# Order of routing, vertical sums and the last Wo product at the end of the attention phase of a fused attention and expert kernel

## The chip, the cores and the metric

One core of one Trainium2 chip. The metric is the device time of one execution in microseconds (us). Three executions of the kernel before are shown, and one profiled execution, on which every reading of the trace rests.

## What is computed

The input is x, 8 batches of 512 x 512 in float32. Each batch goes through an attention block and then an expert block, both with a residual. Cut to what matters:

```
# attention block, for each batch of 8
h  = einsum('ct,cd->dt', x, weights[subject])            # one weight matrix picked per batch
xx = shift(h) - h
v, k, r, g = [(h + xx * maa_p) @ Wp.T  for four p]       # g through gelu
y  = chunked linear attention over 16 heads of 32, with per-head decay, state carried over chunks
x  = x + (groupnorm(y) * ln_w + ln_b) * g @ Wo.T         # "Wo product" and residual
# expert block, on y := x
du = zX * lap_x(y) + zY * lap_y(y) + zR * y * (1 - y)    # Laplacian, reflecting edges
logits = du @ Wr + br                                    # 8 experts
gate, idx = max, argmax of softmax(logits)
pos  = cumsum over all 4096 tokens of one_hot(idx)       # token dropped if pos >= 512
out  = gate * (relu(gate * du @ W1[idx] + b1[idx]) @ W2[idx] + b2[idx])
x    = x + out
```

The cumulative sum runs over all batches in order, so batch b is routed after batch b - 1.

## The kernel before, in words

There are five engines, each with an instruction stream written out by hand. They meet in semaphores only (`wait_ge`, `then_inc`). TensorE (PE) multiplies, ScalarE (ACT) copies out of PSUM and takes exponentials, VectorE (DVE) does the elementwise work and the routing, GpSimd (POOL) does some additions and the scatters, and SyncE's queue (SP) starts the other transfers. Each engine's stream is a sequence of ten bodies, `body(b)` for b = 0 to 9, and then a loop over the eight experts.

A body b with b below 8 computes the four projections of batch b (`project`) and then its attention in four chunks of 128 tokens: `scores`, `mask` on VectorE, `k_decay`, `from_scores`, `from_state`, `squares`, `variance`, `deviation`, `normalize`, `z_high` and `z_low`. It also carries the tail of the batch before (norm of the last chunks, `output_product`, `residual`) and the expert input of batch b - 2 (Laplacian, transposes of du, logits, routing, scatter), spread between the projections. Every product of two float32 matrices in the projections, in Wo and in the experts is done as three products of a high and a low part (`split_product`, lines 485 to 487). PSUM has eight banks, called LOW[0..3] and HIGH[0..3].

The Laplacian of a batch is made row tile by row tile. GpSimd adds the rows above and below (`vertical`, line 1594), ScalarE forms y(1 - y)'s factor (`lap_factor`, line 947), and VectorE does five steps per tile (`laplacian`, lines 1200 to 1208), of which the last (line 1208) needs GpSimd's sum. The last batch has a form of its own: `residual` and `laplacian_row` for each of four row tiles (lines 1237 and 1217 to 1222), then `laplacian_sum` four times (line 1229), which adds GpSimd's four sums. A residual is taken as soon as its Wo block has left TensorE.

Routing is `du_transpose` (line 550; `du_transpose_last`, line 564, for the last batch) on TensorE, `du_evac` (line 964) on ScalarE, `logits` (line 578) on TensorE, `router` part 0 on VectorE up to the counts per expert (lines 1263 to 1287), `prefix` (lines 588 and 589) on TensorE, `router_exp` (line 968) on ScalarE, and `router` part 1 (lines 1292 to 1322) on VectorE. Part 1 scales du by the gate (line 1297), adds the running bases and writes the slots (line 1318), for which it waits until the scatter before has landed. GpSimd's `scatter` (line 1625) waits for the end of part 1 and issues four indirect transfers into the table `slots`.

At the end of the attention phase things stand as follows. Batch 6 is "before last", batch 7 is "last". Body 7 holds the attention of batch 7, and in it GpSimd has, in this order, two decays of batch 7 (`r_decay`, line 1606), the scatter of batch 5, two vertical sums of batch 6, the third decay, and the other two sums. VectorE has the four chunks of masks, and behind each chunk one tile of the Laplacian of batch 6. Body 8 has no projection. It holds the last norm of batch 7, transposes, logits, routing and scatter of batch 6, Wo of batch 7 (`output_product`) and the Laplacian of batch 7. Body 9 has logits, routing and scatter of batch 7. The expert weights of the first two experts are loaded meanwhile and split into a high part on ScalarE (`w_high`, line 869) and a low part on VectorE (`w_low`, line 1356). When the last scatter has landed, SyncE loads the rows of the first expert (line 372), TensorE transposes them (line 792), and the expert loop runs.

The lines that set the order of body 8 on TensorE are

```
variance(b - 1, KT - 1)
du_transpose(b - 2, 0); du_transpose(b - 2, 1); logits(b - 2, 0); ...; logits(b - 2, 3)
prefix(b - 2)
output_product(b - 1)
du_transpose_last(b - 1)
```

and `du_transpose(6, k)` has two banks, so a transpose k >= 2 waits for ScalarE's copy of k - 2.

## Time and profile before

| | |
|---|---|
| median of 3 executions | 1092.33 us (1091.39 to 1097.08) |
| profiled execution, its own time | 1093.02 us |
| its span in the trace | 1090.9 us |
| TensorE busy | 973.0 us, 89% of the span |
| VectorE busy | 721.6 us, 66% |
| ScalarE busy | 502.0 us, 46% |
| GpSimd busy | 186.9 us, 17% |
| mean granted clock of TensorE | 0.957 of 2.4 GHz |

The busy shares in 40 slices of 27.3 us each; a digit is tenths of the slice, and PEclk is the clock that TensorE was granted, in tenths of 2.4 GHz:

```profile
PE   6889999989999999999999999999668389999992
DVE  2775853793888489577938884894697645575641
PEclk9899999999999999999999999999787589999997
```

Times in the text are microseconds from the start of the span. Slices 28 to 31 are the stretch from 764 to 873 us, where the attention phase ends.

### The profile page before, as it was taken

The page shows a single profiled execution, that of the slowest core. Times are in us where ns is not written, and L with a number is a line of the kernel's source. Part 1 is how long each engine was busy: PE and PEld are TensorE (multiplying, and loading weights), DVE is VectorE, ACT ScalarE, POOL GpSimd, SP SyncE. Part 2 cuts the span into 40 slices and gives each one's busy share as a digit, 9 for nine tenths or more (in the row PEclk, how much of TensorE's full clock was granted, in tenths as well). Part 3 has the DMA queues.
Part 4 walks back from the last instruction along what each step waited for, and adds up shares of the span by engine and source line. Part 5 has one row for each costly group of instructions (what it writes and reads, how often), then busy time and mean ns, then how long its engine had stood idle before and what let it go on. Part 6 is the DMA issues. An engine that isn't in the chain of part 4 may idle for free.

```text
span 1090.9 us, 18290 instructions
## 1 busy us (share of the span) xinstructions
PE 973.0 (89%) x7232; PEld 732.9 (67%) x7232; DVE 721.6 (66%) x1413; ACT 502.0 (46%) x807; POOL 186.9 (17%) x134
## 2 busy tenths in 40 slices
PE   6889999989999999999999999999668389999992
PEld 2665786668667767766775677677446278888882
DVE  2775853793888489577938884894697645575641
ACT  3754742663375347337623743573361144444520
POOL 0003010110210031021101101210312203343522
PEclk9899999999999999999999999999787589999997
DMA  7018303002301410230032014102511274758643
GB/s 267 21 38 341 127 1 137 1 1 99 116 1 39 136 41 1 78 136 2 1 118 96 1 40 136 40 1 97 194 40 58 81 248 88 241 125 251 109 56 38
DMA packets 38978, 99.32 MB, mean 91 GB/s; under 512 B 5890, under 2 KB 6146, under 8 KB 34802
## 3 DMA queue, kind: packets, MB, share of 16 engines
q1 hardware_dynamic: 30034, 70.82, 18.8%
q0 software_dynamic: 8864, 27.40, 10.2%
q8 instruction: 55, 0.90, 0.3%
q14 instruction: 25, 0.20, 0.1%
HBM read 58.23 MB, written 35.78 MB: 86 GB/s over the span
## 4 chain that ended last, share of the span: by engine, by line
PE 64%; DVE 14%; ACT 9%; issue 5%; DMA 4%; POOL 1%; SPq 1%; ACTq 0%; DVEq 0%; POOLq 0%
PE bank L485 14%; PE bank L487 14%; PE bank L486 14%; PE bank L494 8%; DMA xw<-in_wcond 3%; PE bank L578 3%; PE bank L610 2%; PE bank L669 2%; PE bank L655 2%; DVE mixed_even L1175 2%; DVE mix_lo L1181 2%; ACT mix_hi L889 2%; ACT mixed_even L879 1%; PE bank L792 1%; DVE mixed_odd L1175 1%
## 5 line engine op out<-in xcount | busy, mean ns | idle before, releaser
L485 PE MATMUL bank<-mix_hi,p_hi 128*128 128x512 f32 x384 | 157.1, 409 | 20.8 <-ACT kr L928 11.6
L487 PE MATMUL bank<-mix_hi,p_lo 128*128 128x512 f32 x384 | 150.8, 393 | 0.0
L486 PE MATMUL bank<-mix_lo,p_hi 128*128 128x512 f32 x384 | 150.4, 392 | 0.0
L494 PE MATMUL bank<-xw 128*128 128x512 f32 x224 | 104.8, 605 | 4.5 <-DMA xw<-in_wcond 4.5
L485 PEld LDWEIGHTS bank<-mix_hi,p_hi 128*128 128x128 f32 x384 | 72.6, 189 | 43.0 <-issue 14.8
L1328 DVE TENSOR_TENSOR att<-bank,decay 128x512 f32<-128x512 f32 x128 | 81.3, 681 | 22.3 <-PE bank L610 18.0
L1670 POOL DMA_INDIRECT out_rows<-res,tok_i x32 | 68.7, 2145 | 141.9 <-DVE res L1545 134.6
L1594 POOL TENSOR_TENSOR att<-x1h 128x512 f32<-128x512 f32 x28 | 43.9, 1579 | 250.0 <-DVE du L1208 158.4
L487 PEld LDWEIGHTS bank<-mix_hi,p_lo 128*128 128x128 f32 x384 | 72.5, 189 | 15.9
L486 PEld LDWEIGHTS bank<-mix_lo,p_hi 128*128 128x128 f32 x384 | 72.6, 189 | 12.7
L1606 POOL TENSOR_TENSOR rdec<-kr,rpow 128x512 f32<-128x512 f32 x24 | 31.3, 1329 | 288.7 <-ACT zt L924 199.2
L494 PEld LDWEIGHTS bank<-xw 128*128 128x128 f32 x224 | 39.7, 189 | 51.3 <-issue 41.0
L1181 DVE TENSOR_TENSOR mix_lo<-mixed_odd,mix_hi 128x512 fp32r<-128x512 f32 x64 | 57.9, 905 | 14.9 <-ACT mix_hi L889 14.9
L889 ACT ACTIVATE mix_hi<-mixed_even 128x512 fp32r<-128x512 f32 x64 | 40.4, 631 | 52.9 <-DVE mixed_even L1175 26.4
L879 ACT ACTIVATE mixed_even<-hs,maa_not 128x512 f32<-128x512 f32 x64 | 46.0, 718 | 40.1 <-DVE mix_lo L1181 39.9
L1175 DVE SCALAR_TENSOR_TENSOR mixed_even<-hs,maa_sb,mixed_even 128x512 f32<-128x512 f32 x64 | 52.7, 824 | 15.3 <-ACT mixed_even L879 15.2
L964 ACT ACTIVATE rdec<-bank 128x512 f32<-128x512 f32 x28 | 16.6, 597 | 97.8 <-PE bank L550 97.8
L1263 DVE TENSOR_TENSOR lg<-bank,rb_sb 128x32 f32<-128x32 f32 x8 | 1.5, 192 | 89.6 <-PE bank L578 89.6
L485 PE MATMUL bank<-wo_hi,z_hi 128*128 128x512 f32 x128 | 52.2, 408 | 9.0 <-issue 9.0
L485 PE MATMUL bank<-p_hi,mix_hi 128*128 128x512 f32 x128 | 54.4, 425 | 5.7 <-DVE mix_lo L1181 5.7
L1374 DVE SCALAR_TENSOR_TENSOR zt<-yc,lnwb,zt 128x128 f32<-128x128 f32 x128 | 55.1, 493 | 0.0
L1175 DVE SCALAR_TENSOR_TENSOR mixed_odd<-hs,maa_sb,mixed_odd 128x512 f32<-128x512 f32 x64 | 53.9, 843 | 1.0
(182 smaller groups left out, 2196.4 us busy)
## 6 DMA issues: line engine op xcount, KB each, us to landing
w_raw<-in_w SPq DMA_DIRECT2D x16, 1024.0 KB, 10.7
slots<-du POOLq DMA_DIRECT2D x8, 1032.0 KB
rows_sb<-slots SPq DMA_DIRECT2D x8, 1032.0 KB, 4.8
xw<-in_x SPq DMA_DIRECT2D x32, 256.0 KB, 2.9
xw<-in_wcond SPq DMA_DIRECT2D x32, 256.0 KB, 3.6
x1h<-in_x SPq DMA_DIRECT2D x8, 1024.0 KB, 5.0
out_rows<-x1h SPq DMA_DIRECT2D x8, 1024.0 KB, 6.2
x1h<-x1h SPq DMA_DIRECT2D x16, 224.0 KB, 4.2
```

Source lines behind the costliest of these rows:

```text
L485: pe.matmul(dst, lhs_hi, rhs_hi, start=start, stop=False)
L486: pe.matmul(dst, lhs_hi, rhs_lo, start=False, stop=False)
L487: return pe.matmul(dst, lhs_lo, rhs_hi, start=False, stop=stop)
L494: last = pe.matmul(dst[:], xw[:, 0, r, m * P:(m + 1) * P], xw[:, 1, r, :], start=r == 0, stop=r == KT - 1)
L879: act.activation(mixed[t % 2][:], hs[:, tt, 1:T + 1], ACT.Copy, scale=maa_not[:, p, tt:tt + 1]).then_inc(s_scaled, 1)
L889: act.activation(mix_hi[:, t % RING, :], mixed[t % 2][:], ACT.Copy).then_inc(s_mhi, 1)
L1175: dve.scalar_tensor_tensor(m, hs[:, tt, 0:T], maa_sb[:, p, tt:tt + 1], m, ALU.mult, ALU.add).then_inc(s_mixed, 1)
L1181: dve.tensor_tensor(mix_lo[:, t % RING, :], mixed[t % 2][:], mix_hi[:, t % RING, :].bitcast(F32), ALU.subtract).then_inc(s_mix, 1)
L1328: dve.tensor_tensor(att[:, i, :], HIGH[i][:], decay[:, i, :, :].rearrange("p h q -> p (h q)"), ALU.mult).then_inc(s_mask, 1)
L1374: dve.scalar_tensor_tensor(z_chunk(zt, c)[:, g], yc[:, c % 2, g * P:(g + 1) * P].rearrange("p (q r) -> p r q", r=KT), lnwb[:, 1, g:g + 1], ...
L1594: pool.tensor_tensor(lv_of(b)[:, n if is_last(b) else n % 2, :], x1h[:, r, :], x1h[:, r + 2, :], ALU.add).then_inc(s_lv, 1)
L1670: pool.indirect_dma_start(out, bass.IndirectOffsetOnAxis(tok_i[:, e, r:r + 1], 0), res[:, e, r, :], None, compute_op=ALU.add).then_inc(s_a ...
```

## The change

It touches the last bodies only:

- GpSimd, body 7: the first two vertical sums of batch 6 come ahead of the scatter of batch 5. Body 8: the four vertical sums of batch 7 come ahead of the scatter of batch 6.
- TensorE, body 8: all four transposes of batch 6, each in a bank of its own, then all four logits, then Wo, then the prefix product of batch 6.
- ScalarE, body 8: the copies of the transposes of batch 6 stand ahead of z_high(7, 2); the exponentials of its routing stand behind the first lap_factor of batch 7. The copies go to the memory of r (`kr[:, 1]`), for batch 6 and 7, where they went to `rdec` and `xw`. The two w_high of expert 1 move from the last chunk of body 7 to the end of body 8.
- VectorE, body 8: w_low(0, 0) goes out of the norm of batch 7; routing part 0 of batch 6 stands behind the last z_low, and part 1 behind the sums of batch 7. Body 9: w_low(0, 0), then both parts of the routing of batch 7, then a wait for all scatters, then w_low(0, 1) and w_low(1, 0).

```diff
--- before.py
+++ after.py
@@ -327,7 +327,7 @@
             return lq_alt if is_before_last(b) else sq[:] if is_last(b) else lq
 
         def dut_of(b, k):
-            return xw_flat[:, k * D:(k + 1) * D] if is_last(b) else dut[:, k % 2, :]
+            return kr[:, 1, k, :] if is_last(b) or is_before_last(b) else dut[:, k % 2, :]
 
         def rows_of(b):
             return LAST_ROWS if is_last(b) else range(KT)
@@ -336,13 +336,15 @@
             return isinstance(b.reg, int) and b.reg + b.off == B - 1
 
         def transpose_bank(b, k):
-            return LOW[k] if is_last(b) else LOW[2 + k % 2] if is_before_last(b) else HIGH[k % 2]
+            if is_before_last(b):
+                return (LOW[2], LOW[3], HIGH[0], HIGH[1])[k]
+            return LOW[k] if is_last(b) else HIGH[k % 2]
 
         def logit_bank(b):
-            return HIGH[0] if is_last(b) else HIGH[3] if is_before_last(b) else HIGH[2]
+            return HIGH[0] if is_last(b) else LOW[0] if is_before_last(b) else HIGH[2]
 
         def prefix_bank(b):
-            return HIGH[1] if is_last(b) else LOW[3] if is_before_last(b) else LOW[1]
+            return HIGH[1] if is_last(b) else HIGH[3] if is_before_last(b) else LOW[1]
 
         def is_before_last(b):
 
@@ -525,8 +527,6 @@
                         pe.wait_ge(s_pev, nxt.at(16, 4 * PV_ + r + 1))
                     else:
                         pe.wait_ge(s_mask, b.at(16, 16))
-                        if r == KT - 1:
-                            pe.wait_ge(s_rt, (b - 1).at(NR, RT_BANK))
                     for k in range(KT):
                         rows_r = slice(r * P, (r + 1) * P)
                         last = split_product(HIGH[r][:], z_hi[:, k, rows_r], z_lo[:, k, rows_r], wo_hi[:, k, :],
@@ -537,13 +537,15 @@
 
                 if k == 0:
                     pe.wait_ge(s_lap, b.at(20, 20))
-                if k >= 2:
-                    pe.wait_ge(s_dev, b.at(4, k - 1))
-                elif is_before_last(b):
+                if is_before_last(b):
                     if k == 0:
                         pe.wait_ge(s_st, (b + 1).at(5, 5))
+                    elif k == 1:
+                        pe.wait_ge(s_pev, (b + 1).at(16, 16))
                     else:
-                        pe.wait_ge(s_pev, (b + 1).at(16, 16))
+                        pe.wait_ge(s_mask, (b + 1).at(16, 16))
+                elif k >= 2:
+                    pe.wait_ge(s_dev, b.at(4, k - 1))
                 else:
                     pe.wait_ge(s_x1, (b + 1).at(4, k + 1))
                 for r in range(KT):
@@ -558,9 +560,7 @@
                     for k in range(KT):
                         if n == 0 and k == 0:
                             pe.wait_ge(s_sd, b.at(4, 4))
-                        if n == 0 and k == 2:
-                            pe.wait_ge(s_dev, (b - 1).at(4, 4))
-                            pe.wait_ge(s_rt, (b - 1).at(NR, RT_PREFIX))
+                            pe.wait_ge(s_rt, (b - 1).at(NR, RT_BANK))
                         last = pe.transpose(transpose_bank(b, k)[:, r * P:(r + 1) * P], du[:, r, k * P:(k + 1) * P], ident)
                         if n == KT - 1:
                             last.then_inc(s_dtr, 1)
@@ -569,7 +569,7 @@
 
                 if k == 0:
                     if is_before_last(b):
-                        pe.wait_ge(s_mask, (b + 1).at(16, 16))
+                        pe.wait_ge(s_sd, (b + 1).at(4, 3))
                     elif not is_last(b):
                         pe.wait_ge(s_x1, (b + 1).at(4, 3))
                     pe.wait_ge(s_cst2, n_cst2)
@@ -585,6 +585,8 @@
                 pe.wait_ge(s_rt, b.at(NR, RT_COUNT))
                 if (b + 2).exists():
                     pe.wait_ge(s_pev, (b + 2).at(16, 4 * PG_ + 2))
+                elif is_before_last(b):
+                    pe.wait_ge(s_x1, (b + 1).at(4, 1))
                 pe.matmul(prefix_bank(b)[:, 0:E], tri, cnt[:], start=True, stop=False, skip_group_check=True)
                 pe.matmul(prefix_bank(b)[:, E:2 * E], ones[:], cnt[:], start=False, stop=True,
                           skip_group_check=True).then_inc(s_pre, 1)
@@ -721,18 +723,14 @@
                     project(b, PR_, LOW, free_r)
                 elif is_last(b - 1):
                     variance(b - 1, KT - 1)
-                    du_transpose(b - 2, 0)
-                    du_transpose(b - 2, 1)
-                    logits(b - 2, 0)
-                    du_transpose(b - 2, 2)
-                    logits(b - 2, 1)
-                    du_transpose(b - 2, 3)
-                    logits(b - 2, 2)
-                    logits(b - 2, 3)
-                    prefix(b - 2)
+                    for k in range(KT):
+                        du_transpose(b - 2, k)
+                    for k in range(KT):
+                        logits(b - 2, k)
                 if (b - 1).exists():
                     output_product(b - 1)
                 if is_last(b - 1):
+                    prefix(b - 2)
                     du_transpose_last(b - 1)
                 if b.exists():
                     project(b, PG_, LOW, free_g, between_g)
@@ -957,8 +955,9 @@
                 for k in range(KT):
                     act.wait_ge(s_dtr, b.at(4, k + 1))
                     if is_last(b):
-                        if k == 0:
-                            act.wait_ge(s_scat, 64 * (B - 1) + N_ZERO)
+                        act.wait_ge(s_log, (b - 1).at(4, k + 1))
+                    elif is_before_last(b):
+                        act.wait_ge(s_pv, 16 * B)
                     elif k >= 2:
                         act.wait_ge(s_log, b.at(4, k - 1))
                     act.activation(dut_of(b, k), transpose_bank(b, k)[:], ACT.Copy).then_inc(s_dev, 1)
@@ -1004,9 +1003,10 @@
                     mix_high(b, 9)
                 if before:
                     z_high(b - 1, 1)
-                    z_high(b - 1, 2)
                 if is_last(b - 1):
                     du_evac(b - 2)
+                if before:
+                    z_high(b - 1, 2)
                 if now:
                     h_scaled(b, 10)
                     h_scaled(b, 11)
@@ -1039,10 +1039,13 @@
                 if lap:
                     router_exp(b - 2)
                 if is_last(b - 1):
+                    lap_factor(b - 1, 0)
                     router_exp(b - 2)
-                    for n in range(KT):
+                    for n in range(1, KT):
                         lap_factor(b - 1, n)
                     top_edge(b - 1)
+                    w_high(Step(0, 0), 1, 0)
+                    w_high(Step(0, 0), 1, 1)
                 if is_last(b - 2):
                     du_evac(b - 2)
                     router_exp(b - 2)
@@ -1068,9 +1071,9 @@
                         deviation(b, c - 1)
                     if is_last(b):
                         lap_factor(b - 1, c)
-                        if c >= 2:
-                            w_high(Step(0, 0), c - 2, 0)
-                            w_high(Step(0, 0), c - 2, 1)
+                        if c == 2:
+                            w_high(Step(0, 0), 0, 0)
+                            w_high(Step(0, 0), 0, 1)
                     if c == KT - 1:
                         squares(b, c)
 
@@ -1402,14 +1405,9 @@
                     mixed_tile(b, 9)
                     mixed_low(b, 8)
                     mixed_low(b, 9)
-                if is_last(b - 1):
-                    dve.wait_ge(s_pv, 16 * B)
-                    w_low(Step(0, 0), 0, 0)
                 if before:
                     z_low(b - 1, 1)
                     normalize(b - 1, KT - 1)
-                if is_last(b - 1):
-                    router(b - 2, 0)
                 if now:
                     mixed_tile(b, 10)
                     mixed_tile(b, 11)
@@ -1451,17 +1449,22 @@
                     dve.wait_ge(s_proj, 16 * B)
                     dve.memset(du_alt[:, :, META_TOKEN + 1:EW], 0.0).then_inc(s_init, 1)
                 if is_last(b - 1):
-                    router(b - 2, 1)
+                    router(b - 2, 0)
+                    dve.wait_ge(s_scat, 64 * (B - 2) + N_ZERO)
                     for n in range(KT):
                         residual(b - 1, (n,))
                         laplacian_row(b - 1, n)
                     for n in range(KT):
                         laplacian_sum(b - 1, n)
+                    router(b - 2, 1)
                 if is_last(b - 2):
+                    dve.wait_ge(s_pv, 16 * B)
+                    w_low(Step(0, 0), 0, 0)
+                    router(b - 2, 0)
+                    router(b - 2, 1)
+                    dve.wait_ge(s_scat, 64 * B + N_ZERO)
                     w_low(Step(0, 0), 0, 1)
                     w_low(Step(0, 0), 1, 0)
-                    router(b - 2, 0)
-                    router(b - 2, 1)
                 if not now:
                     return
                 for c in range(KT):
@@ -1638,20 +1641,20 @@
                 if now and not before:
                     store_zeros()
                 if is_last(b - 1):
-                    scatter(b - 2)
                     for n in range(KT):
                         vertical(b - 1, n)
+                    scatter(b - 2)
                 if is_last(b - 2):
                     scatter(b - 2)
                 if not now:
                     return
                 r_decay(b, 1)
                 r_decay(b, 2)
-                if lap:
-                    scatter(b - 2)
                 if is_last(b):
                     vertical(b - 1, 0)
                     vertical(b - 1, 1)
+                if lap:
+                    scatter(b - 2)
                 r_decay(b, 3)
                 if is_last(b):
                     vertical(b - 1, 2)
```

## Rows read from the trace of the kernel before

**Rows 1.** Chain of waits, 766 to 880 us: start, duration, what.

```profile
778.96 1.24 POOL slots L1625
...
829.31 0.76 PE bank L485
...
868.68 2.73 DMA slots<-du,slot_i
...
876.96 3.65 PE bank L792 x16
```

**Rows 2.** Timeline of VectorE, 766 to 812 us: start, duration, what, idle before.

```profile
766.67 0.19 DVE L1263 TENSOR_TENSOR lg<-bank,rb_sb 128x32 f32<-128x32 f32 x1 [14.10 <-PE bank L578]
...
768.03 1.30 DVE L1269 TENSOR_TENSOR lg<-lg,rs 128x32 f32<-128x32 f32 x1
...
769.36 0.19 DVE L1271 TENSOR_TENSOR lg<-lg,cst 128x32 f32<-128x32 f32 x1
...
785.49 1.67 DVE L1208 SCALAR_TENSOR_TENSOR xw<-hs,zs 128x512 f32<-128x512 f32 x1 [5.29 <-POOL hs L1594]
...
810.92 0.75 DVE L1208 SCALAR_TENSOR_TENSOR xw<-hs,zs 128x512 f32<-128x512 f32 x1
```

**Rows 3.** Timeline of GpSimd, two decays, and the last scatter of batch 6.

```profile
766.77 2.51 POOL L1606 TENSOR_TENSOR rdec<-kr,rpow 128x512 f32<-128x512 f32 x2 [33.19 <-ACT zt L924]
...
837.89 0.96 POOL L1625 DMA_INDIRECT slots<-xw,slot_i  x1 [0.31 <-issue]
```

**Rows 4.** Timeline of VectorE, norm of batch 7, 812 to 830 us.

```profile
815.89 2.28 DVE L1356 TENSOR_TENSOR w_lo<-w_raw,w_hi 128x2048 fp32r<-128x2048 f32 x1
...
819.74 1.49 DVE L1374 SCALAR_TENSOR_TENSOR zt<-yc,lnwb,zt 128x128 f32<-128x128 f32 x4
...
827.92 1.28 DVE L1362 TENSOR_TENSOR z_lo<-zt,z_hi 128x512 fp32r<-128x512 f32 x2
```

**Rows 5.** Timeline of ScalarE, one z_high and the copies for batch 7.

```profile
813.97 0.61 ACT L1093 ACTIVATE z_hi<-zt 128x512 fp32r<-128x512 f32 x1
...
853.37 2.06 ACT L964 ACTIVATE xw<-bank 128x512 f32<-128x512 f32 x4 [7.02 <-PE bank L564]
```

**Rows 6.** Timeline of TensorE, transposes and logits of batches 6 and 7.

```profile
812.08 1.04 PE L550 MATMUL bank<-cst,xw 128*128 128x128 f32 x8
...
817.27 1.84 PE L578 MATMUL bank<-rw_sb,rdec 128*128 128x8 f32 x8 [4.15 <-ACT rdec L964]
...
854.11 3.86 PE L578 MATMUL bank<-rw_sb,xw 128*128 128x8 f32 x32
```

**Rows 7.** Timeline of VectorE, first residual to the end of routing, batch 7.

```profile
834.49 0.69 DVE L1237 TENSOR_TENSOR x1h<-bank,x1h 128x512 f32<-128x512 f32 x1 [1.49 <-PE bank L487]
...
849.49 2.74 DVE L1229 SCALAR_TENSOR_TENSOR du<-att,zs,du 128x512 f32<-128x512 f32 x4
...
858.01 0.19 DVE L1263 TENSOR_TENSOR lg<-bank,rb_sb 128x32 f32<-128x32 f32 x1 [1.38 <-PE bank L578]
...
860.17 0.18 DVE L1292 TENSOR_REDUCE rs<-lg 128x4 f32<-128x32 f32 x1
...
863.59 0.16 DVE L1318 TENSOR_TENSOR slot_i<-rs,trash 128x4 int32<-128x4 f32 x1
...
863.87 0.17 DVE L1322 TENSOR_SCALAR trash<-trash 128x4 f32<-128x4 f32 x1
```

**Rows 8.** Windows: stretch, busy us by engine, granted clock, DMA share, GB/s.

```profile
core 0: us, PE busy (x) PEld busy (x) DVE busy (x) ACT busy (x) POOL busy (x), PEclk, DMA share, GB/s
817.00:829.00 12.00, 9.48 (x44) 9.32 (x44) 7.26 (x26) 2.55 (x6) 0.00 (x0) 0.50 0.00 0
829.00:833.50 4.50, 4.19 (x10) 3.35 (x11) 3.72 (x19) 0.00 (x0) 0.00 (x0) 0.50 0.00 0
833.50:843.00 9.50, 9.26 (x39) 7.10 (x38) 8.25 (x14) 2.45 (x3) 5.85 (x5) 0.98 0.45 160
854.00:857.50 3.50, 3.39 (x30) 3.42 (x31) 2.63 (x2) 1.44 (x3) 0.00 (x0) 0.96 0.02 5
857.50:858.00 0.50, 0.47 (x4) 0.38 (x3) 0.00 (x0) 0.00 (x0) 0.00 (x0) 0.68 0.00 0
```

## The prediction

> **What bounds the kernel now.** I read the engine shares in 40 slices first: TensorE is at 0.9 nearly everywhere, except between 767 and 877 us, where the last batch ends and the experts have not begun. All that the diff touches lies there, so the other 980 us stay. Then I followed the chain of waits through that stretch [rows 1]. It goes from GpSimd's scatters of batch 5 to a vertical sum behind them, into VectorE's work, through the transposes, logits and routing of batch 6 to the last Wo product, which starts at 829.31, and over the last scatter (the last transfer lands at 868.68 + 2.73 = 871.41) to the first expert transpose at 876.96.
>
> The timelines of VectorE and GpSimd show the first stall [rows 2]: the last step of the first Laplacian row of batch 6 starts at 785.49 after 5.29 us of idle time, so VectorE was ready for it at 780.20; GpSimd only then gives it the vertical sum. It ends at 787.16. The masks of batch 7 stand behind it on VectorE. From there VectorE has hardly a gap until 811.67, when the Laplacian of batch 6 is through [rows 2]. The second stall is the order in the body after the last: TensorE runs transposes and logits of batch 6 in turn with ScalarE's copies, low in the clock, then waits for VectorE's counts, and only then starts Wo.
>
> **Part 1, vertical sums ahead of the scatters (batch 6, in the last batch's body).** GpSimd ends its two decays at 766.77 + 2.51 = 769.28 [rows 3]. The two sums take some 1.25 each (two decays took 2.51), so they are done at 771.8, beside VectorE's routing of batch 5. Their cover is GpSimd's idle time up to 778.96. Removed: the idle 5.29 and what L1208 took over its usual 0.75 (the row at 810.92), 1.67 - 0.75 = 0.92, together 6.2 us. Added: a GpSimd addition can hold up a VectorE operation that reads two tensors in SBUF. L1269 took 1.30 beside a decay, where L1271, of the same size, took 0.19 free of it [rows 2, 3]. Two more such additions are two more holds, of 0 to 1.25 each. I take 1.0 each, near L1269's 1.1: -6.2 + 2.0 = **-4.2 us**, at everything up to 811.67. It moves the scatters of batch 5 by 2 us too. The third decay follows them and is asked for only by the next step of the recurrence, which shifts by -4.2 and not by less: 786 for the scatters' end, 787 for the decay's input. In the Trainium skill, page "SBUF — State Buffer", section "Who interferes with whom", a VectorE instruction with two SBUF inputs contends with a GpSimd instruction that reads SBUF; by it both holds are whole and the gain would be 3.7.
>
> **Part 2, w_low(0,0) out of the norm of batch 7.** VectorE's second norm ends at 819.74 + 1.49 = 821.23; the weight subtraction at 815.89, 2.28 long, stood before it, of which 2.2 go, since an instruction's row overlaps the next by some 0.1 [rows 4]. Norm end: 821.2 - 2.2 - 4.2 = 814.8. The last z_high (0.6) and z_low (some 0.7, half of the 1.28 for two, with its start-up [rows 4]) follow: **816.2** for all four z_low.
>
> **Part 3, all transposes, then all logits of batch 6, in banks of their own.** The Laplacian ends at 807.5. Eight transposes took 1.04 at 812.08 [rows 6], so sixteen take 2.1: done by 810 at that clock, by 812 at half of it. ScalarE ends z_high(1) at 813.97 + 0.61 - 4.2 = 810.4, and then copies four in 2.06, as it did for batch 7 [rows 5]: 812.5, and z_high(2), which now stands behind, is out at 813.1, ahead of its use at 814.8, so this move costs nothing. Logits start at 811.0. Each quarter takes 0.97 in the row of batch 7 (3.86 for four) and 1.84 in that of batch 6 at the low clock [rows 6]: 814.9 to 818.4. I take about 816, since the clock will probably fall on the way. Wo then waits for z_low: **816.3 against 829.31**, -13.0, of which 4.2 is part 1.
>
> **Part 4, Wo ahead of its routing.** Routing part 0 takes 2.2 us (858.01 to 860.17 for batch 7 [rows 7]). It now runs beside Wo's first block, 816.3 to 818.5; the first residual needs that block. Before, the block took 834.49 - 829.31 = 5.2 [rows 1, 7], most of it at the low clock. The granted clock was 1.2 GHz (0.50) from 817 to 829 and on to 833.5, with ten products of 0.42, and rose with them (0.98 from 833.5, 39 products of 0.24). From 854 to 857.5 TensorE ran nothing but logits at 2.4 GHz, busy all the time, and it fell to 1.2 GHz right there, at 857.5 to 858 [rows 8]. As it fell behind a stretch of logits alone there, I let Wo start at 1.2 GHz again: first residual at 821.5, still -13.0. From there to the first vertical addition of batch 7, 849.49 - 834.49 = 15.0 of VectorE work stays, GpSimd's sums with it. The last scatter of batch 6 used to be issued by 837.89 + 0.96 = 838.85 [rows 3], before GpSimd's first sum could start (it waits for the third residual, two rows of some 3 us after 834.49), so moving them frees nothing. Wo's 36 other products take 8.6 at 0.24, so the prefix product, now behind them on TensorE, is done by 832, and is asked for at 839. The wait of VectorE for the scatters of batch 5 (landed by about 790) ended long ago, by the 7.4 us worked out below.
>
> **Part 5, behind the sums.** Before: sums from 849.49, 2.74; routing of batch 7 begins at 858.01 [rows 7], 5.8 later, for logits. Now VectorE does in that gap: routing part 1 of batch 6 (860.17 to 863.87 + 0.17, 3.9 [rows 7]) and w_low(0,0), 2.2: 6.1, which is 0.3 more than the logits take. **+0.3.** Scatters of batch 6 then start behind part 1. For batch 7 it is 871.41 - 864.04 = 7.4 from the end of that part to landing [rows 1, 7]; here VectorE writes the new slots 2.2 + 5.6 (863.59 - 858.01) = 7.8 after the same point and must wait for that landing: 0.4 us of slack, no cost, but little to lose. ScalarE's two w_high(1, ...), bounded by 2.28 each as VectorE takes for that size [rows 4], stand behind the top edge, which needs the last residual, near 832; they end by 837, and the first copy of batch 7 is due at 853.37 - 13.0 = 840.4 [rows 5]. The two w_low behind the last landing take 4.6, less than the 5.6 from that landing to the first expert transpose [rows 1], which stay, so they are covered; without that cover they would cost up to 4.6.
>
> **The sum.** -4.2 - 8.8 + 0.3 = -12.7, with 0.2 for a GpSimd scatter held now and then (the one at 778.96 took 1.24 [rows 1], the one at 837.89 took 0.96): **-12.5 us**. The profiled execution has a span of 1090.9 and its own time is 1093.02; it becomes 1080.5. The median of the runs is 1092.33, 0.7 below it, so I predict 1079.8. About 0.5% (5.5 us) is what a measurement of this kernel can tell from no change.
>
> **Rivals.**
> (a) The clock stays at 2.4 GHz from the transposes into Wo. For: TensorE has no idle gap like the 4.15 us ahead of the logits at 817.27 [rows 6]. Against: the fall behind the logits of batch 7. Wo's first block would take 12 x 0.24 = 2.9 and not 5.2: -2.3, 1077.5. Chance 0.17.
> (b) It is low from the first logits on, for batch 6, and for batch 7 too: 818.4 instead of 816.3, +2.1, and 4 x (1.84 - 0.97) = +3.5 on batch 7: 1085.4 with both, 1082 to 1083.3 with one. Chance 0.18.
> (c) The scatters of batch 6 now run beside w_low(0,0) and the routing of batch 7. If the 2.28 us subtraction keeps GpSimd from writing descriptors, the landing moves by up to 2.2, and 0.4 of that is slack: +1.8, 1081.6. Against: the scatter at 837.89, beside VectorE's residual and Laplacian rows, took 0.96, less than the 1.24 at 778.96. Chance 0.1. The same section of "SBUF — State Buffer" in the Trainium skill says that two-port operations on VectorE block GpSimd, which names the four scalings of the routing rather than the subtraction.
> (d) The first stall doesn't go, as the two sums wait for a halo or for the mixing and so stand before the scatters for long. The gain of part 1 is lost: 1084.0. Against: VectorE was idle for 14.10 us before 766.67 [rows 2], so mixing was over. Chance 0.03.
> (e) Slower. Wo starts behind logits alone, and the clock stays at 1.2 GHz, through Wo and into the experts. Each 128x512 product costs 0.42 for 0.24, +0.18. The gain is gone after 70 such products beyond the first twelve, and it is slower by 0.5% from 100 on; through the 36 left of Wo and the 96 of the first expert it is 132 x 0.18 = +24: 1104. Against: before, ten products brought the clock back [rows 8]. Chance 0.02.
>
> **How the numbers follow.** My forecast, -12.5, has 0.5. Range: the lower end is (a) with the holds of part 1 at nothing: 1079.8 - 2.3 - 2.0 = 1075.5; the upper one (b) with (c) in part: 1086.0. Faster by over 0.5% is all but (e) and a part of (b), (c) and (d) together: 0.93. Same 0.04, slower 0.03.
>
> **What would show it.** L1208's first execution for batch 6 without a wait for GpSimd, near 782; L1269 and its neighbours stretched by 2 us; Wo's first product near 816, with the last z_low as what released it; the first rows of Wo at 0.43; VectorE without a gap between the last sums and the routing of batch 7; first expert transpose near 864. Wrong: Wo released by logits instead, a gap before L1318 for a scatter, or a stretch outside 767 to 877 that moves.

## The result and the profile after

The changed kernel takes 1081.71 us (median of 4, 1081.16 to 1082.41) against 1091.86 for the kernel before (4 runs). The ratio is 0.9902, with a 95% interval of 0.9877 to 0.9928: faster by 1.0%. The forecast was 1079.8 us, a change of -12.5 us; measured are -10.2 in the medians and -11.2 in the spans of the two profiled executions (1090.9 to 1079.7).

Line numbers have moved by up to three: 485 is 487, 1208 is 1211, 1269 and 1271 are 1272 and 1274, 1318 is 1321, 1625 is 1628. The timeline of VectorE in body 7, to be held against [rows 2]:

```profile
767.27 0.19 DVE L1266 TENSOR_TENSOR lg<-bank,rb_sb 128x32 f32<-128x32 f32 x1 [14.09 <-PE bank L578]
...
769.96 1.19 DVE L1274 TENSOR_TENSOR lg<-lg,cst 128x32 f32<-128x32 f32 x1
771.18 0.19 DVE L1276 TENSOR_REDUCE rs<-lg 128x4 f32<-128x32 f32 x1
771.41 0.96 DVE L1278 TENSOR_TENSOR lg<-lg,rs 128x32 f32<-128x32 f32 x1
...
782.60 0.75 DVE L1211 SCALAR_TENSOR_TENSOR xw<-hs,zs 128x512 f32<-128x512 f32 x1
```

and that of GpSimd:

```profile
769.83 2.49 POOL L1597 TENSOR_TENSOR hs<-x1h 128x512 f32<-128x512 f32 x2
```

The stall of 5.29 us is gone, and two small operations of 0.19 us have become 1.19 and 0.96 us, each beside one of GpSimd's two sums. The reduction between them kept its 0.19.

TensorE around Wo, to be held against [rows 6] and the start of Wo in [rows 1]:

```profile
808.24 1.91 PE L552 MATMUL bank<-cst,xw 128*128 128x128 f32 x16
811.37 3.71 PE L578 MATMUL bank<-rw_sb,kr 128*128 128x8 f32 x32 [1.22 <-ACT kr L963]
816.69 0.76 PE L487 MATMUL bank<-wo_hi,z_hi 128*128 128x512 f32 x1 [1.61 <-issue]
```

and the clock there (busy us by engine, then granted clock, DMA share, GB/s), against [rows 8]:

```profile
811.30:815.00 3.70, 3.63 (x32) 3.65 (x32) 3.70 (x12) 1.91 (x4) 0.00 (x0) 1.00 0.19 78
816.70:822.00 5.30, 5.30 (x13) 4.14 (x14) 1.85 (x13) 0.00 (x0) 0.00 (x0) 0.50 0.00 0
822.30:830.00 7.70, 7.70 (x35) 6.21 (x34) 7.36 (x13) 2.56 (x4) 0.95 (x1) 1.00 0.12 34
```

In this execution all logits of batch 6 ran at 2.4 GHz. Then TensorE was idle for 1.61 us. The trace names no releaser for Wo's start at 816.69; the last z_low, which Wo waits for, ended at 815.12 + 1.47 = 816.59 (the first line of the next view). Wo began at 1.2 GHz, with 13 products in 5.3 us.

VectorE from the first residual to the slots of batch 7, against [rows 7]:

```profile
815.12 1.47 DVE L1365 TENSOR_TENSOR z_lo<-zt,z_hi 128x512 fp32r<-128x512 f32 x2
...
822.28 0.69 DVE L1240 TENSOR_TENSOR x1h<-bank,x1h 128x512 f32<-128x512 f32 x1 [3.54 <-PE bank L489]
...
837.30 2.74 DVE L1232 SCALAR_TENSOR_TENSOR du<-att,zs,du 128x512 f32<-128x512 f32 x4
...
843.74 2.29 DVE L1359 TENSOR_TENSOR w_lo<-w_raw,w_hi 128x2048 fp32r<-128x2048 f32 x1
845.96 0.19 DVE L1266 TENSOR_TENSOR lg<-bank,rb_sb 128x32 f32<-128x32 f32 x1
...
852.92 0.16 DVE L1321 TENSOR_TENSOR slot_i<-rs,trash 128x4 int32<-128x4 f32 x1 [1.20 <-DMA slots<-xw,slot_i]
```

and GpSimd's first two scatters of batch 6, against the last one in [rows 3]:

```profile
844.64 2.25 POOL L1628 DMA_INDIRECT slots<-xw,slot_i  x1 [7.93 <-DVE trash L1325]
847.20 0.97 POOL L1628 DMA_INDIRECT slots<-xw,slot_i  x1 [0.31 <-issue]
```

This is the new wait. The first scatter lasts until 846.89, which is 0.86 behind the end of the weight subtraction at 846.03, about one ordinary issue, and VectorE stands for 1.20 us before it may write new slots. The chain of waits names the transfer, and ends as before:

```profile
849.74 3.10 DMA slots<-xw,slot_i
...
857.98 2.73 DMA slots<-du,slot_i
...
866.24 3.65 PE bank L790 x16
```

**Where the 11.2 us are.** Cut the trace by rows of VectorE and TensorE: start of the routing of batch 5 (L1263, now L1266), end of the Laplacian of batch 6, start of Wo, first residual, first sum of batch 7, start of its routing, first expert transpose. The whole of it is called the stretch below.

| us | to Laplacian end | to Wo | to residual | to sums | to routing 7 | to experts | stretch |
|---|---|---|---|---|---|---|---|
| before | 45.00 | 17.64 | 5.18 | 15.00 | 8.52 | 18.95 | 110.29 |
| changed | 40.56 | 8.86 | 5.59 | 15.02 | 8.66 | 20.28 | 98.97 |
| difference | -4.44 | -8.78 | +0.41 | +0.02 | +0.14 | +1.33 | -11.32 |

The rest of the difference of the spans is +0.6 ahead of the stretch and -0.5 behind it. What lies ahead is touched by e7, e8 and e11 alone (the decays of batches 2 to 6), yet it differs by up to 5.5 us between profiled executions (the routing of batch 5 began between 763.5 and 769.0); what lies behind took 212.5 to 214.8. So the experiments are read by the stretch, and the whole times only show the sum.

### The profile page after: what moved, and what is told of

It reads as the page before. It is cut to its first block, busy times and chain, and to the rows that moved or that the text cites. A ratio compares the mean times of both kernels' runs of the same rounds, so it can differ in the third digit from the quotient of the medians.

```text
span 1079.7 us, 18295 instructions
## 1 busy us (share of the span) xinstructions
PE 970.0 (90%) x7232; PEld 730.5 (68%) x7232; DVE 722.5 (67%) x1413; ACT 501.7 (46%) x807; POOL 188.1 (17%) x134
## 3 DMA queue, kind: packets, MB, share of 16 engines
q0 software_dynamic: 8864, 27.40, 10.2%
## 4 chain that ended last, share of the span: by engine, by line
PE 64%; DVE 15%; ACT 9%; issue 5%; DMA 4%; SPq 1%; POOL 1%; ACTq 0%; DVEq 0%; POOLq 0%
PE bank L487 15%; PE bank L489 14%; PE bank L488 14%; PE bank L496 8%; DMA xw<-in_wcond 3%; PE bank L612 2%; PE bank L671 2%; PE bank L578 2%; PE bank L657 2%; DVE mixed_even L1178 2%; DVE mix_lo L1184 2%; ACT mix_hi L887 2%; ACT mixed_even L877 1%; PE bank L790 1%; DVE mixed_odd L1178 1%
## 5 line engine op out<-in xcount | busy, mean ns | idle before, releaser
L963 ACT ACTIVATE rdec<-bank 128x512 f32<-128x512 f32 x24 | 14.3, 598 | 93.5 <-PE bank L552 93.5
L1266 DVE TENSOR_TENSOR lg<-bank,rb_sb 128x32 f32<-128x32 f32 x8 | 1.5, 191 | 84.0 <-PE bank L578 84.0
L1359 DVE TENSOR_TENSOR w_lo<-w_raw,w_hi 128x2048 fp32r<-128x2048 f32 x16 | 36.5, 2287 | 25.4 <-ACT w_hi L867 18.1
```

The lines of the kernel that those rows point to most:

```text
L1359: dve.tensor_tensor(w_lo[:, e, w, :, :], w_raw[:, e, w, :, :], w_hi[:, e, w, :, :].bitcast(F32), ALU.subtract).then_inc(s_wlo, 1)
```

## The experiments

The runs share a chip in groups of four. The ratios are to runs of the kernel before beside them.

| run | time, us | ratio (95%) | to Lapl. | to Wo | to resid. | to rout. 7 from sums | to experts | stretch |
|---|---|---|---|---|---|---|---|---|
| e1 | 1084.24 | 0.9931 (0.9911-0.9952) | 45.03 | 8.87 | 4.99 | 8.65 | 20.25 | 102.81 |
| e2 | 1088.96 | 0.9971 (0.9950-0.9991) | 40.63 | 17.75 | 5.33 | 8.52 | 18.89 | 106.13 |
| e3 | 1079.16 | 0.9888 (0.9853-0.9923) | 40.64 | 8.87 | 4.79 | 8.87 | 18.93 | 97.13 |
| e4 | 1081.02 | 0.9893 (0.9862-0.9924) | 41.16 | 11.06 | 5.47 | 8.57 | 19.31 | 100.59 |
| e5 | 1081.72 | 0.9886 (0.9844-0.9928) | 40.66 | 11.87 | 3.96 | 11.62 | 19.31 | 102.44 |
| e6 | 1079.19 | 0.9878 (0.9841-0.9915) | 38.90 | 9.50 | 5.55 | 8.65 | 20.47 | 98.09 |
| e7 | 1078.39 | 0.9876 (0.9847-0.9905) | 38.03 | 9.76 | 4.71 | 8.84 | 19.99 | 96.36 |
| e8 | 1074.19 | 0.9832 (0.9800-0.9864) | 37.93 | 9.19 | 4.51 | 9.07 | 19.09 | 94.82 |
| e9 | 1082.66 | 0.9914 (0.9892-0.9937) | 40.58 | 10.40 | 4.86 | 8.85 | 20.16 | 99.89 |
| e10 | 1081.78 | 0.9906 (0.9883-0.9928) | 40.68 | 10.18 | 5.61 | 8.66 | 20.35 | 100.52 |
| e11 | 1075.61 | 0.9849 (0.9825-0.9874) | 37.96 | 8.88 | 4.90 | 8.75 | 19.00 | 94.51 |
| e12 | 1082.70 | 0.9908 (0.9890-0.9926) | 41.15 | 8.88 | 4.81 | 8.86 | 20.08 | 98.81 |

Residual to sums is 15.02 to 15.04 in all of them and is left out.

**e1: part 1 undone.**

```diff
-                if is_last(b):
-                    vertical(b - 1, 0)
-                    vertical(b - 1, 1)
                 if lap:
                     scatter(b - 2)
+                if is_last(b):
+                    vertical(b - 1, 0)
+                    vertical(b - 1, 1)
```

> The changed kernel with the two sums of batch 6 behind the scatter of batch 5 again (part 1 undone). My theory: the first wait comes back whole, VectorE's routing of batch 5 loses its two holds (about 1.8 us), and all that follows shifts: +4.4 us against the changed kernel, span near 1084.1, and last step of the first Laplacian row of batch 6 idle for 5.3 us before it. Rival: later stages have slack enough (the body after the last is bounded by something of its own), then less than +2.

The first segment went from 40.56 back to 45.03, +4.47, as expected. The stretch rose by 3.84 only, because Wo's first block took 4.99 and not 5.59 there. That block lay between 4.5 and 5.6 in every run but e5, and by 0.8 apart in two executions of the same kernel (e12), so 0.6 of a single stretch can't be put down to a variant. The span expected (1084.1) was missed by 4, since this execution reached the routing of batch 5 at 764.6 already.

**e2: the kernel before, with part 1 alone** (the reverse of the same edit).

> The kernel before with part 1 alone. My theory: the parts add up, -4.4 us against the kernel before (span near 1086.5), Wo still starts behind the counts of batch 6. Rival: parts overlap, as Wo waits for the routing anyway and the logits meet a low clock: less than -2.

Stretch -4.16, first segment -4.37, and nothing changed behind it (17.75 to Wo). The parts add up.

**e3: w_low(0,0) into the gap before the first residual.**

```diff
                 if is_last(b - 1):
                     router(b - 2, 0)
+                    dve.wait_ge(s_pv, 16 * B)
+                    w_low(Step(0, 0), 0, 0)
...
                 if is_last(b - 2):
-                    dve.wait_ge(s_pv, 16 * B)
-                    w_low(Step(0, 0), 0, 0)
```

> The changed kernel with w_low(0,0) moved from between the two routings into VectorE's idle time of 3.5 us ahead of the first residual. My theory: the weight subtraction is what held GpSimd's first scatter of batch 6 (2.25 us for 0.96), so this scatter takes about 1.0 again, the wait of 1.2 us ahead of the slots of batch 7 goes, and the time falls by 1.3 us (span near 1078.3). The routing of batch 7 starts when its logits are out, at the same time as now. Rival 1: what held the scatter is not the subtraction (start-up of the descriptors or the store of batch 7): it stays at 2.2 us, no gain. Rival 2: the first residual comes later by the subtraction, +2.

The timeline of GpSimd for the first of these scatters in this run:

```profile
840.15 1.00 POOL L1628 DMA_INDIRECT slots<-xw,slot_i  x1 [7.93 <-DVE trash L1325]
```

and that of VectorE:

```profile
814.97 2.29 DVE L1359 TENSOR_TENSOR w_lo<-w_raw,w_hi 128x2048 fp32r<-128x2048 f32 x1
817.78 0.69 DVE L1240 TENSOR_TENSOR x1h<-bank,x1h 128x512 f32<-128x512 f32 x1 [0.52 <-PE bank L489]
...
841.68 0.19 DVE L1266 TENSOR_TENSOR lg<-bank,rb_sb 128x32 f32<-128x32 f32 x1 [2.35 <-PE bank L578]
...
847.28 0.16 DVE L1321 TENSOR_TENSOR slot_i<-rs,trash 128x4 int32<-128x4 f32 x1
```

The scatter is back at 1.00, L1321 has no wait, and the last segment is 18.93, -1.35. The subtraction fits the gap with 0.52 left. Both rivals fall. The stretch fell by 1.84; the rest of that is a shorter first block of Wo (4.79) less 0.21 at the routing of batch 7.

**e4: w_low(0,0) back inside the norm** (the same call in front of the last `normalize`, as in the kernel before).

> The changed kernel with w_low(0,0) back inside the norm of batch 7 (part 2 undone). My theory: last z_low and Wo's start 2.2 us later, and with them the first residual; the scatter of batch 6 is not held, which gives 1.3 back: +0.9 us in all. Rival: Wo's start is set by logits or by the clock rather than by z_low, then Wo starts as now and the time falls by 1.3.

To Wo +2.20, exactly the term of part 2. Scatter 0.99, and 0.97 of the last segment came back. A wait of 0.35 stayed ahead of the slots, since the logits of batch 7 were out 0.3 sooner after the sums than in e3 (8.57 for 8.87). It ends on the last transfer, in the chain of waits of this run:

```profile
850.66 3.19 DMA slots<-xw,slot_i
```

No scatter was held here, and the landing at 853.85 still came 7.85 after the end of routing part 1 (846.00). The stretch is 1.62 longer and not 0.9: 0.6 of that came in the first segment, which the edit does not touch and which e12 shows at 41.15 as well.

**e5: fillers against the fall of the clock.**

```diff
                     for k in range(KT):
                         du_transpose(b - 2, k)
+                    filler(5)
                     for k in range(KT):
                         logits(b - 2, k)
+                        filler(2)
```

where `filler(n)` issues n products of `wo_hi` with itself into HIGH[2].

> The changed kernel with thirteen extra products of 128x512 into a bank that nobody reads (HIGH[2], which Wo overwrites later): five between the transposes and the logits of batch 6 and two behind each quarter of the logits. My theory: it is the little work of this stretch that lets the granted clock fall ahead of Wo. With the fillers Wo starts at 2.4 GHz, its first block takes 2.9 us instead of 5.6 (4.8 to 5.6 in the runs so far), and the stretch from the routing of batch 5 to the first expert transpose falls from 199.0 to about 196.5 us. The fillers' own 3.1 us lie in TensorE's two gaps (1.2 and 1.6 us) but for some 0.3. Rival: the clock falls all the same, then the stretch is the same or up to 0.5 longer.

(The "199.0" and the figures after it in this and the next expectation are a slip of 100 in the subtraction; the stretch of the changed kernel is 99.0, and 196.5 and 197.2 stand for 96.5 and 97.2.) TensorE's transposes of batch 6 and then windows of this run, with columns as above:

```profile
809.52 2.59 PE L552 MATMUL bank<-cst,xw 128*128 128x128 f32 x16
...
811.80:818.00 6.20, 6.20 (x45) 5.72 (x44) 5.11 (x14) 2.93 (x6) 0.00 (x0) 0.98 0.01 3
818.00:819.00 1.00, 1.00 (x4) 0.90 (x5) 0.51 (x4) 0.00 (x0) 0.00 (x0) 0.50 0.00 0
```

TensorE was busy without a gap and the clock still fell to 1.2 GHz just before 818, in the last quarter of the logits, when eleven of the thirteen fillers had run. The expected gain did not come. Wo started 3.0 later after the Laplacian, and the fillers alone don't explain that: the transposes, which stand ahead of the first filler, ran at 1.2 GHz here (2.59 for 1.91), and in e8, where they did not, the same fillers moved Wo by 0.3 against e11. Wo's first block was short, 3.96, as the clock was back at 2.4 GHz from 821 on. This profiled execution was also the slowest of the run's four (1084.80, the others from 1076.78). It shows half of rival (b) of the prediction: the logits of batch 7 took 6.97, where the changed kernel has 4.00, all at 1.2 GHz,

```profile
842.83 6.97 PE L578 MATMUL bank<-rw_sb,kr 128*128 128x8 f32 x32
```

and the segment that they bound grew from 8.66 to 11.62. Whether the fillers had a part in that is not shown; in e8, with the same fillers, these logits took 4.42. Whether denser fillers would hold the clock was not tried.

**e6: sums behind routing part 0.**

```diff
                 if is_last(b):
+                    pool.wait_ge(s_rt, (b - 2).at(NR, 14))
                     vertical(b - 1, 0)
                     vertical(b - 1, 1)
```

> The changed kernel with GpSimd's first two sums of batch 6 held until VectorE has done routing part 0 of batch 5 (fourteenth step), so that they run beside the masks, which read PSUM. My theory: the 1.76 us that VectorE lost between the start of this routing and the first mask (5.86 us in the changed kernel, 4.10 in the one before) were two holds by GpSimd's additions; they go, 5.86 becomes 4.1, and the stretch to the first expert transpose falls by 1.8, to 197.2 us. Rival: the holds move to the masks or to the state's step behind them, and nothing is gained.

```profile
768.71 0.19 DVE L1274 TENSOR_TENSOR lg<-lg,cst 128x32 f32<-128x32 f32 x1
...
769.16 0.19 DVE L1278 TENSOR_TENSOR lg<-lg,rs 128x32 f32<-128x32 f32 x1
...
770.11 0.68 DVE L1331 TENSOR_TENSOR att<-bank,decay 128x512 f32<-128x512 f32 x1
```

The timeline of VectorE in this run has both operations at 0.19 again, 4.09 from routing to first mask, and the masks at their 0.68 beside GpSimd's sums. The first segment fell by 1.66. Half of it was lost again later, where the logits of batch 6 ended last (9.65 behind the Laplacian, against 7.25 in the changed kernel, with the same instructions at a lower clock)

```profile
808.46 6.11 PE L578 MATMUL bank<-rw_sb,kr 128*128 128x8 f32 x32 [1.22 <-ACT kr L963]
```

and the wait ahead of the slots was 1.57. Stretch -0.88. As the changed kernel's own logits take 3.71 in one execution and 5.04 in another (e12), it is open how much of this loss the edit brought.

**e7: the decays behind it as well, for batches 2 to 7.**

```diff
+                if lap:
+                    pool.wait_ge(s_rt, (b - 2).at(NR, 14))
                 r_decay(b, 1)
                 r_decay(b, 2)
```

> The changed kernel with GpSimd's first two decays of batches 2 to 7 held until VectorE has done routing part 0 of the batch two back (and the sums of batch 6 behind them). My theory: two more holds of 0.8 and 1.1 us (L1268 and L1269 in the kernel before) lie on the chain of every one of these six batches. From routing start to first mask 5.86 becomes 2.3 in the last batch and 4.1 becomes 2.3 in the others; the time falls by 1.8 a batch where VectorE's counts and masks are what TensorE waits for there, 8 to 12 us in all. Rival: in the middle of the kernel TensorE has so little idle time (1.2 us twice here) that less than 4 us are gained.

From routing to first mask 2.15 to 2.18 in every batch, so the holds are gone: the two by the decays in each, and in the last also the two by the sums. But the distance from one batch's routing to the next stayed at 98.8 to 99.3 (98.9 to 99.4 in the changed kernel). The timeline of VectorE in the middle of this run shows what became of it:

```profile
575.52 0.29 DVE L1347 COPY state<-bank 128x128 f32<-128x128 f32 x1 [2.71 <-PE bank L634]
```

and the same instruction in the changed kernel:

```profile
576.73 0.29 DVE L1347 COPY state<-bank 128x128 f32<-128x128 f32 x1 [0.65 <-PE bank L634]
```

VectorE's 2 us are now idle time in front of TensorE, which in these batches has the condition product of the next one in its queue there. The rival holds. Only body 7, which has no next batch, gains: mask 3.68 earlier, 1.15 of that given back, 1.0 of it where the later sums held L1353 (0.72 for 0.29) and the four scalings (2.25 for 1.68). First segment -2.53, stretch -2.61.

**e8 and e11: the parts together, with and without fillers** (e3 and e7, and in e8 those of e5).

> All that the theories favour: w_low(0,0) ahead of the first residual, the decays and sums behind routing part 0, and the fillers. If the parts add up: 1.35 + 8 to 12 + 2.5, so 12 to 16 us below the changed kernel, near 1067. Rival: the fillers or the later sums cost what they give, 1070 or above.

> w_low(0,0) ahead of the first residual and the decays and sums behind routing part 0, without the fillers. My theory: the fillers did nothing, so the stretch is that of the run with decays moved less 1.35: 95.0 us (94.8 with fillers), and the time 2 to 5 us below the changed kernel run beside it. Rival: the fillers did help there, 96.5 or more.

Stretch 94.82 and 94.51: the fillers do nothing, and e7's 96.36 less 1.35 is 95.0. e11 takes 1075.61, ratio 0.9849 (0.9825 to 0.9874) to the kernel before, below the interval of the changed kernel beside it (e12). It beats both. The medians of e11 and e12 are 7.1 us apart. Their profiled executions are 8.0 apart: 4.3 in the stretch, 2.7 ahead of it and 1.0 behind it. The 2.7 is not the decays' doing, as from the routing of batch 0 to that of batch 5 the two took 495.0 and 495.8, and e7 495.6. The 12 to 16 us expected of e8 rested on e7's wrong gain in the middle batches and on the fillers.

**e9: Wo waits for the counts of batch 6.**

```diff
+                if is_last(b - 1):
+                    pe.wait_ge(s_rt, (b - 2).at(NR, RT_COUNT))
                 if (b - 1).exists():
                     output_product(b - 1)
```

> The changed kernel with one wait more: Wo's first product waits for the counts of batch 6 (step 8 of its routing), as it had to in the kernel before. My theory: most of Wo's earlier start (12.6 us) comes from what stands ahead of the routing, and this order by itself is worth only the 1.5 us from the last z_low (816.6) to the counts (818.2). Stretch from the routing of batch 5 to the first expert transpose: 98.97 us in the changed kernel (the 199.0 of the expectations before is a slip of 100), here 100.5. Rival: the longer gap on TensorE costs clock as well, 102 or more.

To Wo +1.54, with Wo released by the counts. The stretch rose by 0.92 only, as Wo's first block took 4.86. So TensorE's wait for the counts, by itself, is worth 1.5 of the 13. It is not the whole of the old order: in the kernel before, routing part 0 stood ahead of the last two z_low on VectorE, and the last of these ended at 827.92 + 1.28 = 829.20 [rows 4], 0.1 ahead of Wo. That order of VectorE was not put back in any run. Of the 8.78 us between the Laplacian and Wo, e4, e9 and e10 give back 2.2, 1.5 and 1.3 one at a time; the other 3.7 have no run of their own.

**e10: transposes and logits in turn.**

```diff
-                    for k in range(KT):
-                        du_transpose(b - 2, k)
-                    for k in range(KT):
-                        logits(b - 2, k)
+                    du_transpose(b - 2, 0)
+                    du_transpose(b - 2, 1)
+                    logits(b - 2, 0)
...
+                    logits(b - 2, 3)
```

> The changed kernel with the transposes and logits of batch 6 in the old order, in turn (banks, waits and copies as changed). My theory: copies then wait for transposes that stand behind logits, z_high(2) behind them comes 2 us later, and still Wo moves only from 816.7 to about 817.2, since the norm sets its start: stretch 99.0 to 99.5. Rival: z_low comes so late, or the logits meet the low clock, that Wo starts 1.5 to 2 later, stretch 100.5 to 101.

```profile
811.09 1.28 PE L578 MATMUL bank<-rw_sb,kr 128*128 128x8 f32 x8
812.22 1.09 PE L552 MATMUL bank<-cst,xw 128*128 128x128 f32 x4
813.11 3.42 PE L578 MATMUL bank<-rw_sb,kr 128*128 128x8 f32 x16
816.38 0.77 PE L487 MATMUL bank<-wo_hi,z_hi 128*128 128x512 f32 x1
```

The timeline of TensorE has the last two quarters of the logits at 3.42, as in the kernel before, and Wo directly behind them, 1.3 us later than in the changed kernel. The rival holds: in turn, the logits set Wo's start. The last z_low came 0.8 later after the Laplacian, still 0.6 ahead of Wo.

**e12: the changed kernel again.**

> The changed kernel again, beside the others on the same chip. If the stretch is all that the variants change, its stretch is 98.5 to 99.5 again and the differences of whole times beyond those of the stretches come from the first 60 us or so, which no variant touches.

Stretch 98.81 against 98.97, though the segments differ by 0.6 and 0.8 in opposite ways (40.56 and 41.15, 5.59 and 4.81). That is how far one segment of one execution can be trusted. The span is 2.9 longer: 1.7 ahead of the stretch, of which 1.4 came before the routing of batch 0, and 1.3 behind it. TensorE's logits of batch 6 and Wo, VectorE's last z_low, and two windows:

```profile
813.69 5.04 PE L578 MATMUL bank<-rw_sb,kr 128*128 128x8 f32 x32 [1.22 <-ACT kr L963]
819.03 0.76 PE L487 MATMUL bank<-wo_hi,z_hi 128*128 128x512 f32 x1 [0.29 <-issue]
...
817.45 1.48 DVE L1365 TENSOR_TENSOR z_lo<-zt,z_hi 128x512 fp32r<-128x512 f32 x2
...
815.00:816.00 1.00, 1.00 (x10) 1.00 (x10) 1.00 (x5) 0.52 (x2) 0.00 (x0) 0.91 0.00 0
816.00:817.00 1.00, 1.00 (x6) 1.00 (x6) 1.00 (x4) 0.00 (x0) 0.00 (x0) 0.50 0.00 0
```

Here the clock fell within the logits, just before 816, and they ended at 818.73, only 0.2 ahead of the last z_low at 818.93. In the first execution that distance was 1.5.

## Why the prediction was right, and where it was not

- **Part 1**, forecast -6.2 + 2.0 = -4.2: measured -4.44, -4.47 and -4.37 (result, e1, e2). The two holds cost 1.76 (4.10 to 5.86 from routing to first mask). By the page "SBUF — State Buffer" of the Trainium skill, section "Who interferes with whom", both would have been whole, 2.5; they were 1.0 and 0.77 long. The rule's mechanism agrees: the reduction, with one input, was not held, and neither were masks that read PSUM (e6).
- **Part 2**, forecast 2.2: 2.20 in e4.
- **Part 3**, forecast Wo 13.0 earlier: 12.62 on the clock of the trace and 13.22 from the routing of batch 5. The last z_low bound it at 816.59, as said, with logits out at 815.08 (I had "about 816"). But that is a near tie, and the 1.5 between the two in this execution is luck: over the runs with this order the same logits took 3.71 to 6.11, in e12, the same kernel, they ended 0.2 ahead of the last z_low, in e3 0.16, and in e6 they came last. This is where rival (b) begins.
- **Part 4**: the clock was at 1.2 GHz for Wo again, as assumed, and the block took 5.59 for 5.18. Rival (a) was seen in no run; the smallest block is 3.96, in e5. The prediction let the clock fall within the logits; it fell behind them in the first execution and within them in e12. Rival (b) was seen in halves, low from nearly the first logits of batch 6 in e6, and for all of batch 7 in e5, where its price was 2.97 for the 3.5 forecast. The other term, Wo's wait for the counts, is 1.5 (e9). The prediction has the counts as what released Wo in the kernel before; the last z_low, behind them on VectorE, came later still.
- **Part 5**, +0.3 at the sums: +0.14. Here the prediction failed in one step: "0.4 us of slack, no cost, but little to lose", with 0.2 set aside for held scatters. It cost 1.33. Both terms were off. The 0.4 was not there: it took the landing as 7.4 after part 1, from batch 7, and for batch 6 it was 7.85 without any hold (e4). And the first scatter was taken at its usual length, where it ran beside w_low(0,0), which the same change had put there, and took 1.26 longer. So one of the named signs of being wrong, a gap before L1318 (now L1321) for a scatter, did appear. I had this as rival (c), at 1.8 us and a chance of 0.1, and argued it down with a scatter beside residual rows; 837.89 + 0.96 [rows 3] lay beside short operations, while the 2.28 us subtraction [rows 4] is a long one. e3 and e4 show that the subtraction did it, from two sides. The section "Who interferes with whom" of the page "SBUF — State Buffer" in the Trainium skill says that such an instruction, with two SBUF inputs, contends with a GpSimd instruction that reads SBUF and not with one that only writes it. Here it held a scatter's issue, 2.25 us for 1.00, and the scatter takes its slots from `slot_i` in SBUF. Under rival (c) the prediction turned to the section's sentence on two-port operations and so to the scalings; the sentence on two inputs, which it had used in part 1, fits what happened. No run separates what such an issue reads from what it writes.
- The total: forecast -12.5, the stretch gives -11.3, and the 1.33 of part 5 with the 0.41 of Wo's block are more than that difference. The -10.2 of the medians is smaller again, as the profiled execution of the kernel before (1093.02) was 1.2 above the median of its runs, that of the changed kernel (1081.82) 0.1. The first expert transpose came at 866.24, where the prediction names 864.
- Rival (d) is refuted by L1211 without a wait, (e) by 35 products of 0.22 from 822.3 on.

## What to carry to other kernels

When work is moved off a chain, look at what it will stand beside on the other engine, instruction by instruction: here two moved additions cost 1.8 of 6.2 us and one moved subtraction 1.3. A slack of 0.4 us must be worked out from the transfer in question and not from the next one like it, which landed 0.4 sooner (e4). Here the long elementwise operation with both inputs in SBUF did best where GpSimd was idle (e3), and GpSimd's additions did least harm beside masks, which read PSUM (e6). And a wait removed from an engine gives time only where the next engine has nothing else queued: without the decays' two holds the first mask came 1.9 us sooner after the routing in every batch (e7), which gave 0.9 in the last one (first segment 38.90 in e6, 38.03 in e7) and nothing in the five before.

## What the runs showed of the hardware

- A VectorE subtraction over 128x2048 in SBUF held the issue of a GpSimd indirect transfer until it was over: 2.25 or 2.26 us in the eight profiled executions in which the two met, 0.99 or 1.00 in the six in which they did not.
- A GpSimd addition or product over 128x512 held one small VectorE operation of two SBUF inputs each (0.96 to 1.30 us for 0.19) and let a reduction through. Two inputs were not a condition: in the changed kernel the 128x2 L1221, with one, took 1.25 and 1.23 for 0.16 beside the sums of batch 7 (at 829.54 and 833.77), and in e7 the four scalings took 2.25 for 1.68.
- The granted clock fell while TensorE was busy all the time, in the last quarter of logits with eleven of the 128x512 products ahead of and among them (e5). The 32 products of batch 7's logits took 4.00 us in the changed kernel, at a mean granted clock of 0.90, and 6.97 at 0.50 in e5. In two executions of the same kernel the clock fell behind the logits of batch 6 and within them (3.71 and 5.04 us).
